# One half of the first graph's input moved from SyncE's queue to ScalarE's in a four-layer graph network

## The diff under test

The load of rows 256 to 511 of graph 0's x is issued by ScalarE, ahead of `a12`. SyncE issues the first half and then everything else in the order that it had. Destinations, semaphores, sizes and the tables of orders are the same.

```diff
         @block.sync
         def _(sp):
-            def load_x(g):
-                for j in range(2):
+            def load_x(g, halves):
+                for j in halves:
                     half = x_in[g, 2 * P * j:2 * P * (j + 1), :].rearrange("(t p) d -> p t d", p=P)
                     sp.dma_start(x[g][:, 2 * j:2 * j + 2, :], half).then_inc(x_loaded[g][j], 16)
...
-            load_x(0)
+            load_x(0, (0,))
             sp.dma_start(w0t_s, w0t.rearrange("(p c) n -> p c n", p=P)).then_inc(w0t_loaded, 16)
             load_w(w0_s[:, :, 0:D], w0, w0_loaded)
-            load_x(1)
+            load_x(1, (0, 1))
             load_adj(0)
             load_adj(1)
...
         def _(act):
             sc = nc.scalar
             w = Walk("act")
+            late = x_in[0, 2 * P:4 * P, :].rearrange("(t p) d -> p t d", p=P)
+            act.dma_start(x[0][:, 2:4, :], late).then_inc(x_loaded[0][1], 16)
             act.dma_start(a12[:, :, :], a12_in.rearrange("(p c) n -> p c n", p=P)).then_inc(a12_loaded, 16)
```

## What the kernel has to compute

```python
h = jnp.maximum(_layernorm(x, axis=-1), 0.0)
x = x + _L0_gnn_ref(h, adj, L0_gnn_w, L0_gnn_a1, L0_gnn_a2)   # one head
...
def _L0_gnn_ref(features, graph, w, a1, a2):
    hidden = jnp.einsum('bni,io->bno', features, w)
    s1 = hidden @ a1
    s2 = hidden @ a2
    e = jax.nn.leaky_relu(s1 + jnp.swapaxes(s2, 1, 2), negative_slope=ALPHA)
    e = jnp.where(graph == 0, NEG_INF, e)
    attn = jax.nn.softmax(e, axis=-1)
    h_prime = jnp.einsum('bij,bjo->bio', attn, hidden)
    return jax.nn.elu(h_prime)
```

## Baseline

| | before |
|---|---|
| time, median of 3 runs | 305.8 us (305.27 to 305.94) |
| the profiled execution, its time | 306.55 us |
| its span, slowest core (of 8: 302.9 to 304.8) | 304.8 us |
| PE busy | 283.2 us (93%) |
| DVE busy | 253.4 us (83%) |
| ACT busy | 222.3 us (73%) |
| POOL busy | 92.6 us (30%) |
| moved by DMA | 20.68 MB, mean 68 GB/s |
| an x load of 256 KB, median from issue to landing | 5.4 us |

### Its profile

The page is one execution under the profiler, slowest core; times in us unless marked ns, Lnnn a source line. Parts: engine busy times, 40 slices in busy tenths (PEclk is TensorE's granted clock), DMA queues, the critical chain, the costliest instruction groups (busy, mean ns, idle before and its releaser), DMA issues. The chain is left out here.

```text
span 304.8 us, 7661 instructions; the slowest of 8 cores (302.9 to 304.8 us)
## 1 busy us (share of the span) xinstructions
PE 283.2 (93%) x2714; PEld 224.5 (74%) x2714; DVE 253.4 (83%) x654; ACT 222.3 (73%) x526; POOL 92.6 (30%) x153
## 2 busy tenths in 40 slices
PE   7989888999999998898999899899897999999994
PEld 6668667878777787686867668578784887878773
DVE  3496878999987979999998599989999958778575
ACT  1479863999985899645896167995498869987840
POOL 2300142500000263636820035443882843000000
PEclk9999999999999999999999999999999999999999
DMA  6992006390360380000000720045000090900003
GB/s 160 273 268 94 1 0 135 75 204 5 80 130 3 66 181 33 2 2 3 3 2 0 156 54 2 0 88 124 2 2 1 6 204 6 205 1 2 0 30 110
DMA packets 14683, 20.68 MB, mean 68 GB/s; under 512 B 2227, under 2 KB 7350, under 8 KB 14646
## 3 DMA queue, kind: packets, MB, share of 16 engines
q1 hardware_dynamic: 14502, 20.20, 27.7%
q10 hardware_dynamic: 144, 0.00, 0.0%
HBM read 6.56 MB, written 1.05 MB: 25 GB/s over the span
## 5 line engine op out<-in xcount | busy, mean ns | idle before, releaser
L894 ACT ACTIVATE probs<-probs,shift 128x512 f32<-128x512 f32 x128 | 92.1, 725 | 17.4 <-DVE shift L1089 17.3
L1089 DVE CUSTOM_DVE_ANT_0 probs<-pscore,mask 128x512 f32<-128x512 f32 x128 | 83.9, 683 | 7.6 <-PE pscore L1418 6.9
L1425 PE MATMUL ptrans<-ident,probs 128*128 128x128 f32 x544 | 78.3, 275 | 3.9 <-ACT probs_t L903 2.3
L1425 PEld LDWEIGHTS ptrans<-ident,probs 128*128 128x128 f32 x544 | 62.5, 140 | 19.2 <-issue 6.8
L903 ACT ACTIVATE probs_t<-ptrans 128x512 f32<-128x512 f32 x93 | 53.9, 597 | 11.6 <-PE ptrans L1425 10.8
L1418 PE MATMUL pscore<-stack 96*128 96x512 f32 x128 | 51.7, 455 | 3.2 <-DVE shift L1089 1.6
L1170 DVE SCALAR_TENSOR_TENSOR edges<-pscore,steep_sj,edge_t 128x512 bf16<-128x512 f32 x60 | 40.2, 738 | 1.5 <-issue 1.1
L722 POOL COPY rb<-rinv 128x512 f32<-128x512 f32 x8 | 5.8, 719 | 83.4 <-DVE rinv L1103 83.4
L1452 PE MATMUL pout<-probs_t,val 128*32 128x256 f32 x480 | 29.0, 382 | 1.3 <-ACT val L821 1.0
L1418 PEld LDWEIGHTS pscore<-stack 96*128 96x128 f32 x128 | 22.1, 189 | 8.7 <-DVE shift L1089 3.1
L531 DVE COPY probs_t<-ptrans 128x512 f32<-128x512 f32 x35 | 23.6, 685 | 5.4 <-PE ptrans L1425 5.3
(11 more groups left out here) (211 smaller groups left out, 528.6 us busy)
## 6 DMA issues: line engine op xcount, KB each, us to landing
stack<-split SPq DMA_DIRECT2D x96, 128.0 KB, 2.4
probs_t<-in_adj SPq DMA_DIRECT2D x4, 512.0 KB, 11.8
x<-in_x SPq DMA_DIRECT2D x4, 256.0 KB, 5.4
result<-hn SPq DMA_DIRECT2D x3, 256.0 KB, 2.3
w_v<-in_wv SPq DMA_DIRECT2D x2, 256.0 KB, 8.6
w_qk<-in_wg SPq DMA_DIRECT2D x1, 512.0 KB, 4.5
ot<-in_w0t SPq DMA_DIRECT2D x1, 256.0 KB, 5.8
w_s<-in_w SPq DMA_DIRECT2D x1, 256.0 KB, 6.5
```

The lines of the kernel that those rows point to most:

```text
L894: sc.activation(buf[:, :], buf[:, :], ACT.Exp, scale=-1.0, bias=shift[g][:, step[2]:step[2] + 1], accum_out=sums[g][:, b, t, head:head + 1 ...
L1089: vec.tensor_tensor_reduce(out=probs[turn(step, SCORES) % RING][:, :], in0=pscore[turn(step, SCORE_BANKS) % 3][:, :], in1=mask[g][:, t, :] ...
L1425: last = nc.tensor.transpose(dst[:, P * c:P * c + P], src[:, P * c:P * c + P], ident[:, :])
```

## A guess before measuring

PE was busiest over the span (93%), but the change acts in the first microseconds, where loads bound everything. About 0.3 us gained, some lost in following waits, left 0.2 us: 305.6 us, range 304.9 to 306.4.

## Measured

Slower: a run takes 1.1% more time than it did.

| | before | after |
|---|---|---|
| time, median of 3 runs | 305.8 us | 309.35 us (309.29 to 309.35) |
| ratio, 95% interval | | 1.0108 [1.0085, 1.0131] |
| profiled execution, its time | 306.55 us | 309.35 us |
| its span, slowest core | 304.8 us | 307.6 us |
| its span, fastest core | 302.9 us | 302.2 us |

The account below looks back on a forecast made before the run.

Parts of the forecast that it names:

- The first half may land 0.2 to 0.8 us later: Graph 0's x at the start: its halves now share bandwidth, 256 KB at 293 GB/s being 0.9 us.
- A hole that earlier issues may fill: Transfers from 5 to 6 us ran at 129 GB/s, against 293 earlier; loads issued about 0.48 us sooner may fill this.
- The slack behind it absorbs the delay: Behind graph 0's chain, DVE's 0.82 us of waiting and PE's 1.14 us idle absorb the first half's later landing.
- The strongest way to a slower kernel: First half 0.9 us late, graph 1's x gains nothing, PE starts layers up to 0.9 late: 306.7 us; slower overall 0.17.
- Graph 1's x lands 0.2 to 0.5 us sooner, about 0.3 us gained: Graph 1's second half lands sooner through earlier issue, shortening DVE's 1.70 us wait before 12.17; about 0.3 us gained in sum.

## Afterwards

### Why the prediction was wrong

The prediction was 305.6 us (304.9 to 306.4), no measurable difference; the kernel took 309.35 us.

**Main cause.** TensorE's clock. Issued on two queues at 0.79 and 0.80 us, the two halves of graph 0's x share the DMA engines, and the half that DVE uses first was there at 6.16 to 6.31 us on four of the eight cores, where it had been at 3.92 to 4.10 us. TensorE has identity matmuls to do, on these cores until 6.3 to 7.0 us. Then it idled 2.3 to 2.5 us on two of them (0 and 4), was granted 1.2 GHz instead of 2.4 from about 9.3 to 16 us, and did the start of layer 0 at half speed. Those two cores took 307.6 us against 302.2 to 304.3 us for the rest, and the slowest core is the metric. With the loads left as changed and 40 identity matmuls in place of 27 the kernel took 306.38 us; with the loads left as in the kernel before and 12 of them it took 308.13 us. With both halves on SyncE's queue and the second issued first, the half that is used first came 0.8 to 1.9 us late on six cores, the clock fell again, and the kernel took 309.11 us: ScalarE's queue is not needed for the loss.

**"The first half may land 0.2 to 0.8 us later": the term was mis-sized.** It was 2.1 to 2.3 us on cores 0, 2, 4 and 7 and -0.1 to 0.5 us on the others. I had priced the sharing with the second half by the bandwidth of one good microsecond (256 KB at 293 GB/s). Two things were left out of that. The transfers slow down from about 4.2 us on (to between 2 and 130 GB/s from 4.2 to 5.1 us on six cores of the kernel before, and to 164 and 131 GB/s from 5.1 to 6.0 us on the other two). And the cores of a pair do not get equal rates: from 1.8 to 4.2 us the late cores moved 153 to 175 GB/s after the change, the others 269 to 279. So the late cores had moved 367 to 420 KB in all when the slow stretch came, less than the 512 KB of the two halves. Part of it was to be read before the change: the second half reached DVE at 6.38 us on core 3 and at 5.64 on core 0, while on core 7, the one whose timeline I had read, it was used at 5.33 us without a wait. The first half had only been ahead of the slow stretch. With the second half issued 0.8 us after the first, on ScalarE's queue, the first half was there at 3.53 to 4.35 us on all cores, which shows the second half beside it to be the cause of the delay. That did not save the kernel, which took 310.57 us: the second half then came at 6.72 to 8.50 us, DVE's order takes its statistics ahead of the first half's normalisation, and TensorE waited all the same.

The Trainium skill, "DMA: Bandwidth & Descriptors", section "Issuing engines are not separate DMA queues", says that loads started by different engines run on the same DMA engines and interleave, and that issuing on several saves only the sequencer's time. This case agrees: 0.5 us of issue was saved and 2 us of landing lost on half the cores.

**"A hole that earlier issues may fill": it moved and was not filled.** On core 7, where the prediction had read 129 GB/s from 5 to 6 us, the rate was 131 GB/s from 5.1 to 6.0 us before; after the change it was 261 there and 126 GB/s from 4.2 to 5.1 us.

**"The slack behind it absorbs the delay": right for the data.** Cores 2 and 7 got x just as late, 6.19 and 6.16 us, kept their clock and took 303.9 and 304.3 us, as much as before (303.9 and 304.8). That the slack held for 2.3 us was more than the 0.82 us named for it: on core 2 DVE's waits for graph 1's two halves (1.44 and 1.06 us before) were gone, and the first transposes of attention started at 22.17 us against 21.67.

**The step that failed most: the wait was priced as a shift of time only.** The strongest way to a slower kernel that the prediction named was a delay of 0.9 us, passed on one for one, to 306.7 us. What TensorE does during the wait was left out, though the kernel's identity matmuls stand there for nothing else. On core 0 the identity matmuls end at 6.83 us and the first transposes start 3 us after the landing of x (6.31 and 9.28 us), so there every landing after about 3.9 us opens an idle stretch. The 6.8 us at 1.2 GHz are worth 3.4 us, an estimate from half the speed, and the first transposes of attention start at 25.32 us on core 0 against 22.17 on core 2, which had the late data without the slow clock: 3.15 us between them, and 3.7 us in the spans.

The Trainium skill, "TensorE: Matmul & The Clock Gate", section "What's actually happening", says that the throttled state is the default and that activity releases it. The runs agree: with 12 identity matmuls four transposes still took 1.06 us at 10.25 us, against 0.69 with 27.

**"Graph 1's x lands 0.2 to 0.5 us sooner, about 0.3 us gained": right in direction, mostly too small, and of no use.** On the cores whose first half was in time, its second half was used at 10.25 us instead of 12.46 (core 6), at 10.82 instead of 11.47 (core 1), at 10.98 instead of 12.14 (core 5) and at 11.44 instead of 11.88 (core 3); cores 1 and 5 took 1.5 us less than before (302.2 and 302.5 against 303.7 and 304.0, one execution of each kernel). A gain on some cores does not count where others set the time.

**What stays open.** Why the transfers slow down from about 4.2 us on, and why one core of each pair moves less than the other before that; a run with one core of a pair alone was not made. And why the clock fell on some cores and not on others: cores 2 and 7 idled 2.89 and 2.78 us ahead of their first transposes and kept it, cores 0 and 4 idled 2.45 and 2.32 us and lost it. The 27 identity matmuls had taken 4.65 and 4.73 us on the first two and 5.20 and 5.34 us on the other two, so their clock had risen later; but with the halves swapped on one queue a core with 5.11 us lost it after 1.77 us of idling and one with 5.19 us kept it after 1.74 us. So the length of the wait alone does not tell which core falls.

### What to carry to other kernels

Before a load is moved, split or issued elsewhere, look at what TensorE does while it waits for it: where the wait outlasts the work that keeps TensorE busy, its price is not the wait but the microseconds at 1.2 GHz behind it, here 3.4 us on the core that sets the time. The second queue added no bandwidth: from 1.8 to 4.2 us a pair of cores moved 432 to 453 GB/s after the change and 423 to 457 before. The piece that is used first should be ahead of the others on the DMA engines, and the one that its reader takes next right behind it: here the kernel lost both when the two went side by side and when the second went 0.8 us later. Read the landing on every core and not on the slowest one alone, since the metric is a maximum over cores: 1.5 us gained on two cores here were worth nothing.

### What the runs showed of the hardware that was not expected

- Holding back the second half by 0.8 us, on its own queue, delayed its use by 1.9 to 3.2 us against the changed kernel on the cores that had been in time there (cores 1, 3, 5 and 6: 7.41 to 8.50 us in place of 5.32 to 5.59), by when SyncE had issued the transposed weight ahead of it. That this is the reason was not tried.
- The longer TensorE's clock stayed low, the longer the span: with the halves swapped on one queue 305.3 and 305.8 us for cores 1 and 5 (which were at 1.2 GHz for about 3.4 us), 306.5 us for core 0 (about 6.8 us), 303.5 to 304.1 us for the cores without one. On cores 1 and 5 it fell although TensorE had idled only 1.00 and 0.94 us ahead of its first transposes.
- A single core is enough: with 40 identity matmuls and the loads as changed only core 7 fell in the profiled execution, and it was the slowest at 305.6 us, with the other seven between 302.4 and 304.7 us. That execution took 307.35 us, against 306.02 to 306.51 us for the seven executions without a fall.
- The kernel before is not free of it: in 4 of 24 executions a core or two fell, and these were the four longest, 306.76 to 307.57 us. That is the spread which a time of this kernel has without any change.
